# Routing weights laid out over partitions by DMA in place of matrix products, in a cross-attention and mixture-of-experts kernel

### Which function is being tuned?

```python
x = x + einsum('etf,efh->eth', gelu(einsum('eth,efh->etf', layernorm(x), ctx)), ctx)
h = layernorm(x).reshape(2048, 128)
shared = silu(h @ ws_gate) * (h @ ws_up) @ ws_down
scores = sigmoid(h @ gate_w.T)
topk_w, topk_idx = top_k(scores, 2)
topk_w = topk_w / (topk_w.sum(-1, keepdims=True) + 1e-20) * 2.5
route = zeros((T, E)).at[arange(T)[:, None], topk_idx].set(topk_w)
eo = einsum('etm,emh->eth', silu(einsum('th,ehm->etm', h, w_gate)) * einsum('th,ehm->etm', h, w_up), w_down)
out = x + einsum('te,eth->th', route, eo) + shared
```

### What does the change do?

A group's routing weights are still transposed, but come as f32 in 16 rows (`routeT[E, 2, T]`, two buffers). Eight DMAs from the SP queue then fill `routes[:, s, :]`, each from two rows of `routeT`, each row 64 times. There is one buffer for each slot, so that a DMA of group g waits until the same slot of group g-1 has been used. `gated` is now written to `pR`, and `act` is its product with `routes`. The hardware loops are gone; group 0 goes through layer norms and attention in halves of two sequences, the gate and up weights of the first four slots are loaded and split ahead of the rest, and the order of the work on each engine is a written list.

```diff
@@ sync
+            def spread_route(g, s):
+                sp.wait_ge(rt_ok, g + 1)
+                if g >= 1:
+                    sp.wait_ge(act_ok, (g - 1) * SLOTS + s + 1)
+                sp.dma_start(routes[:, s, :], routeT[2 * s:2 * s + 2, g % 2, :].unsqueeze(1).to_broadcast([2, M, T])
+                             ).then_inc(ld_r[s], 16)
...
+            sp.dma_start(wraw[:, 0, 0:W0], w_gate[:, 0:W0]).then_inc(ld_w0[0], 16)
...
+            spread_route(0, 0)
+            spread_route(0, 1)
...
+            spread_route(2, 3)
+            store(0, 4, 1)
+            spread_route(2, 4)
...
@@ gpsimd
-            pool.tensor_copy(spread[0:RPARTS * E, :, :, :], spread16[0:RPARTS * E, :, :, :]).then_inc(spread_ok, 1)
@@ scalar
-                a.copy(routeT[:, :], pA[:, :]).then_inc(rt_ok, 1)
+                if g >= 2:
+                    for s in range(SLOTS):
+                        a.wait_ge(ld_r[s], 16 * (g - 1))
+                a.copy(routeT[:, g % 2], pA[0:E, :]).then_inc(rt_ok, 1)
@@ vector
+            def gate_up(n):
+                v.wait_ge(silu_ok, n + 1)
+                v.wait_ge(up_ps, n + 1)
...
+                    v.wait_ge(act_ok, n - 1)
+                v.tensor_tensor(pR[n % 2][:, :], pU[n % 2][:, :], silu_s[:, n % 2], ALU.mult).then_inc(gated_ok, 1)
...
+            def apply_route(n):
+                v.wait_ge(gated_ok, n + 1)
+                v.wait_ge(ld_r[n % SLOTS], 16 * (n // SLOTS + 1))
+                if n >= FBUF:
+                    v.wait_ge(actL_ok, n - FBUF + 1)
+                v.tensor_tensor(act[:, n % FBUF], pR[n % 2][:, :], routes[:, n % SLOTS], ALU.mult).then_inc(act_ok, 1)
@@ tensor
-                pe.matmul(pR[(k - 1) % 2][:, :], spread[:, k - 1].rearrange("e a m -> e (a m)"), routeT[:, :],
-                          start=True, stop=True).then_inc(r_ps, 1)
...
-            with pe.Fori(0, NG - 1) as g:
-                slots(g, True)
-            slots(NG - 1, False)
+            gate(0, W_G0, W_G0)
+            up(0, W_U0, W_U0)
+            gate(1)
+            attend_out(2)
+            gate(2, W_G, W_G)
+            gate(3)
+            route_transposes(0)
...
```

More of the change, by code:

```diff
@@ L197, in xattn_moe_kernel @@
         up_ps = sem("up_ps")
-        r_ps = sem("r_ps")
+        ld_r = [sem(f"ld_r{s}") for s in range(SLOTS)]
         silu_ok = sem("silu_ok")
@@ L210, in xattn_moe_kernel, with n_ev, cols @@
         st_out = sem("st_out")
[L212 to L222, removed]
+        def n_ev(g, half=1):
+            return half + 1 if g == 0 else g + 2
+        def cols(half):
+            return slice(half * HT, (half + 1) * HT)
+        W_SH, W_G0, W_U0, W_G, W_U, W_SHD, W_D = 1, 2, 3, 4, 5, 6, 7
         block = es.enter_context(nc.Block())
@@ L255, in _ @@
[L255 to L258, removed]
+            sp.dma_start(wraw[:, 2], w_down).then_inc(ld_w[2], 16)
+            spread_route(0, 0)
+            spread_route(0, 1)
+            spread_route(0, 2)
+            spread_route(0, 3)
+            spread_route(0, 4)
+            spread_route(0, 5)
+            spread_route(0, 6)
@@ L259, in _ @@
+            spread_route(2, 6)
+            spread_route(2, 7)
+            store(4, 8, 2)
+            spread_route(3, 0)
+            spread_route(3, 1)
+            spread_route(3, 2)
+            spread_route(3, 3)
+            spread_route(3, 4)
+            spread_route(3, 5)
+            spread_route(3, 6)
+            spread_route(3, 7)
+            store(8, 12, 3)
+            store(12, 14, 4)
+            store(14, 16, 5)
             sp.wait_ge(st_out, 16 * (NG + 1))
@@ L270, in chain, with constants, ln1_scales0 @@
                 pool.wait_ge(pool_seq, seq[0])
[L272 to L279, removed]
+            def constants():
+                chain(pool.memset(mhalf[:, :], -0.5))
+            def ln1_scales0(half):
+                b0, b1 = 2 * half, 2 * half + 2
+                pool.wait_ge(mv1_ok, n_ev(0, half))
+                chain(pool.tensor_scalar(ve1[:, b0:b1], mv1[:, b0:b1, 1], EPS, None, op0=ALU.add))
+                pool.tensor_tensor(rs1[:, b0:b1], ve1[:, b0:b1], mhalf[:, 0:2], ALU.pow).then_inc(rs1_ok, 1)
@@ L292, in w_lo @@
+            def w_lo(lo, raw, hi, which):
+                pool.wait_ge(whi_ok, which)
                 pool.tensor_tensor(lo, raw, hi.bitcast(f32), ALU.subtract).then_inc(wlo_ok, 1)
             def x_lo(g):
[L296 to L312, removed]
@@ new lines, in _ @@
+            sh_lo(0, wlo_ok, W_SHD)
+            w_lo(wL[:, 2], wraw[:, 2], wH[:, 2], W_D)
+            x_lo(1)
+            ln2_scales(2)
+            act_lo(0)
+            act_lo(1)
+            act_lo(2)
+            act_lo(3)
+            act_lo(4)
+            act_lo(5)
+            act_lo(6)
+            act_lo(7)
+            sh_lo(1, actL_ok, 8)
+            act_lo(8)
+            act_lo(9)
+            act_lo(10)
+            ln2_scales(3)
+            x_lo(2)
+            act_lo(11)
@@ new lines, in _ @@
+            act_lo(12)
+            act_lo(13)
+            act_lo(14)
+            act_lo(15)
+            sh_lo(2, actL_ok, 16)
+            act_lo(16)
+            act_lo(17)
+            act_lo(18)
+            x_lo(3)
+            act_lo(19)
+            act_lo(20)
+            act_lo(21)
+            act_lo(22)
+            act_lo(23)
+            sh_lo(3, actL_ok, 24)
+            act_lo(24)
+            act_lo(25)
+            act_lo(26)
+            act_lo(27)
+            act_lo(28)
+            act_lo(29)
@@ L479, in _ @@
-            with a.Fori(0, NG - 1) as g:
-                slots(g, True)
-            slots(NG - 1, False)
+            silu(2)
+            ln2_evac(1)
+            silu(3)
+            x_hi(1)
+            silu(4)
+            act_hi(0)
+            act_hi(1)
+            act_hi(2)
+            silu(5)
+            act_hi(3)
+            silu(6)
+            logit_silus(1)
+            act_hi(4)
+            silu(7)
+            ln2_apply(2, 0, 2)
+            sh_silu_(1, pU[0])
+            silu(8)
@@ new lines, in _ @@
+            route_evac(1)
+            act_hi(5)
+            ln2_apply(2, 2, 4)
+            act_hi(6)
+            silu(9)
+            sh_hi(1)
+            act_hi(7)
+            silu(10)
+            ln2_evac(2)
+            act_hi(8)
+            silu(11)
+            x_hi(2)
+            silu(12)
+            y_copy(0)
+            act_hi(9)
+            logit_silus(2)
+            act_hi(10)
+            silu(13)
+            act_hi(11)
+            silu(14)
+            silu(15)
+            silu(16)
@@ new lines, in _ @@
+            ln2_apply(3, 0, 2)
+            sh_silu_(2, pU[0])
+            route_evac(2)
+            ln2_apply(3, 2, 4)
+            act_hi(12)
+            act_hi(13)
+            act_hi(14)
+            act_hi(15)
+            silu(17)
+            silu(18)
+            ln2_evac(3)
+            sh_hi(2)
+            act_hi(16)
+            silu(19)
+            act_hi(17)
+            y_copy(1)
+            x_hi(3)
+            silu(20)
+            logit_silus(3)
+            act_hi(18)
+            silu(21)
@@ new lines, in _ @@
+            act_hi(19)
+            silu(22)
+            act_hi(20)
+            silu(23)
+            act_hi(21)
+            sh_silu_(3, pU[0])
+            route_evac(3)
+            act_hi(22)
+            silu(24)
+            act_hi(23)
+            sh_hi(3)
+            silu(25)
+            y_copy(2)
+            silu(26)
+            act_hi(24)
+            silu(27)
+            act_hi(25)
+            silu(28)
+            act_hi(26)
+            silu(29)
+            act_hi(27)
+            silu(30)
@@ L484, in _ @@
+            act_hi(28)
+            silu(31)
+            act_hi(29)
+            y_copy(3)
         @block.vector
@@ L527, in residual @@
             def residual(g):
[L528 removed]
+                v.wait_ge(att_ps, n_ev(g))
                 sl = xs[:, g * GB:(g + 1) * GB, :]
[L530 to L536 removed]
@@ L538, in ln2_aggregate, with ln2_stats, ln2_aggr @@
-            def ln2_aggregate():
-                for b in range(GB):
+                v.tensor_tensor(sl, o_bank[g][:, :].rearrange("s (b h) -> s b h", h=H), sl, ALU.add).then_inc(x1_ok, 1)
+            def ln2_stats(b0, b1):
+                v.wait_ge(x1_ok, n_ev(b0 // GB, (b0 % GB) // 2 if b1 - b0 == 2 else 1))
+                for b in range(b0, b1):
+                    last = v.bn_stats(st2[:, b, :], xs[:, b, :])
+                chain(last)
+            def ln2_aggr(b0, b1):
+                for b in range(b0, b1):
@@ new lines, in apply_route, with last_out_add @@
+            def apply_route(n):
[4 more added lines that the diff above has]
+                v.tensor_tensor(act[:, n % FBUF], pR[n % 2][:, :], routes[:, n % SLOTS], ALU.mult).then_inc(act_ok, 1)
+            def last_out_add(half):
+                g = NG - 1
+                for b in range(2 * half, 2 * half + 2):
+                    v.wait_ge(yt_ps, g + 1 + b)
```

(306 more changed lines are left out.)

835 lines of the change are left out of this document (378 added, 457 removed).

### Where does the old version spend its time?

One profiled execution on the slowest core, in us unless ns is written; L12 is line 12 of the kernel. 1 busy time (PEld: TensorE's weight loads), 2 busy tenths in 40 slices (PEclk: granted clock), 3 DMA queues, 4 the chain that ended last, 5 costly groups with the idle time before them and its releaser, 6 DMA issues.

```text
span 128.5 us, 1998 instructions
## 1 busy us (share of the span) xinstructions
PE 111.8 (87%) x530; PEld 88.4 (69%) x532; DVE 91.8 (71%) x272; ACT 66.3 (52%) x122; POOL 71.5 (56%) x80
## 2 busy tenths in 40 slices
PE   6763794699979999969999995999999699999991
PEld 2232783697758888657788884878888478888881
DVE  2785279864997699772987898369799854975612
ACT  4022836362569735447775443778554364736310
POOL 5357259380509889428079873524987625474610
PEclk9999779856999999999999999999999999999999
DMA  3889950000000000000020000002000000200002
GB/s 75 259 259 325 235 156 9 0 5 0 0 0 0 0 3 0 5 5 0 0 82 0 0 0 0 0 0 82 0 0 0 0 0 0 82 0 0 0 0 82
DMA packets 3142, 5.33 MB, mean 42 GB/s; under 512 B 630, under 2 KB 1654, under 8 KB 3136
## 3 DMA queue, kind: packets, MB, share of 16 engines
q1 hardware_dynamic: 3136, 5.27, 13.9%
HBM read 4.22 MB, written 1.05 MB: 41 GB/s over the span
## 4 chain that ended last, share of the span: by engine, by line
PE 53%; DVE 21%; issue 13%; DMA 6%; SPq 3%; ACT 2%; DVEq 1%
DMA wraw<-in_w_gate 6%; PE pU L771 4%; PE pU L773 4%; PE pU L772 4%; PE pR L802 4%; PE pG L771 3%; PE pR L743 3%; PE pG L773 3%; PE pG L772 3%; PE pA L758 3%; DVE xn L500 3%; PE pY L819 3%; PE pY L820 3%; PE pY L826 3%; DVE rparts L598 3%
## 5 line engine op out<-in xcount | busy, mean ns | idle before, releaser
L326 POOL TENSOR_TENSOR actL<-act,actH 128x512 fp32r<-128x512 f32 x30 | 38.7, 1290 | 30.3 <-ACT actH L418 29.8
L609 DVE TENSOR_TENSOR gated<-pU,silu_s 128x512 f32<-128x512 f32 x32 | 22.0, 690 | 18.1 <-PE pU L773 10.5
L412 ACT ACTIVATE silu_s<-pG 128x512 f32<-128x512 f32 x32 | 19.1, 596 | 23.0 <-PE pG L773 23.0
L617 DVE TENSOR_TENSOR act<-pR,gated 128x512 f32<-128x512 f32 x32 | 21.6, 684 | 1.4 <-PE pR L802 0.7
L418 ACT CAST actH<-act 128x512 fp32r<-128x512 f32 x30 | 18.4, 615 | 0.5
L771 PE MATMUL pG<-xH,wH 128*128 (+1 forms) x32 | 13.0, 406 | 0.0
L802 PE MATMUL pR<-routeT,spread 128*128 128x512 f32 x32 | 12.6, 398 | 0.3 <-issue 0.3
L771 PE MATMUL pU<-xH,wH 128*128 (+1 forms) x32 | 12.8, 401 | 0.0
L773 PE MATMUL pG<-xH,wL 128*128 (+1 forms) x32 | 12.7, 396 | 0.0
L773 PE MATMUL pU<-xH,wL 128*128 (+1 forms) x32 | 12.6, 394 | 0.0
L772 PE MATMUL pG<-xL,wH 128*128 (+1 forms) x32 | 12.6, 394 | 0.0
(11 more groups left out here) (120 smaller groups left out, 217.0 us busy)
## 6 DMA issues: line engine op xcount, KB each, us to landing
xs<-in_x SPq DMA_DIRECT2D x3, 256.0 KB, 4.9
out_dram<-xs SPq DMA_DIRECT2D x3, 256.0 KB, 2.2
wraw<-in_w_gate SPq DMA_DIRECT2D x1, 512.0 KB, 7.2
wraw<-in_w_up SPq DMA_DIRECT2D x1, 512.0 KB, 12.8
wraw<-in_w_down SPq DMA_DIRECT2D x1, 512.0 KB, 11.7
csT<-in_ctx_t SPq DMA_DIRECT2D x1, 462.0 KB, 9.2
cs<-in_ctx_kv SPq DMA_DIRECT2D x1, 462.0 KB
xs<-in_x SPq DMA_DIRECT2D x2, 128.0 KB, 2.7
```

Source lines behind the costliest of these rows:

```text
L326: pool.tensor_tensor(actL[:, i], act[:, i], actH[:, i].bitcast(f32), ALU.subtract).then_inc(actL_ok, 1)
L412: a.activation(silu_s[:, i], pG[i][:, :], ACT.Silu).then_inc(silu_ok, 1)
L609: v.tensor_tensor(gated[:, (k - 1) % GBUF], pU[i][:, :], silu_s[:, i], ALU.mult).then_inc(gated_ok, 1)
L617: v.tensor_tensor(act[:, j], pR[i][:, :], gated[:, (k - 1) % GBUF], ALU.mult).then_inc(act_ok, 1)
```

### What were the times without the change?

| | |
|---|---|
| median of 3 runs | 129.5 us (128.41 to 129.88) |
| profiled execution | 130.31 us, its span 128.5 us |
| mean granted TensorE clock | 0.96 |
| busy: PE, PEld | 111.8 us (87%), 88.4 us (69%) |
| busy: DVE, POOL, ACT | 91.8 us (71%), 71.5 us (56%), 66.3 us (52%) |
| the chain that ended last | PE 53%, DVE 21%, issue 13%, DMA 6%, SP queue 3% |
| DMA | 5.33 MB, of which 4.22 MB read from HBM; mean 42 GB/s |

### Faster or slower?

The kernel now needs 174.6% more time.

| | before | after |
|---|---|---|
| median | 129.03 us (128.41 to 129.88, 4 runs) | 354.24 us (353.69 to 355.82, 4 runs) |
| ratio, 95% interval | | 2.746 (2.729 to 2.763) |
| span of the profiled execution | 128.5 us | 354.0 us |
| mean granted TensorE clock | 0.96 | 0.686 |

The kernel takes 2.7 times as long. First the page of the kernel after: its span, the busy times, three lines of the 40 slices, the DMA queue, the chain that ended last, and two of the DMA issues.

A forecast was written before the change was run, and what follows sets the result against it. The prediction took the routing-weight DMAs, on two engines, as the bound: start near 37 us, 32 times 7.0 us is 223 us, some 7 us at the end, together 267 us. Predicted: 265 us, range 195 to 355.

The forecast's parts named there:

- the DMAs would become the bound and run back to back: Expert groups: the routing-weight transfers need 56 us per group against the 23.66 us in which TensorE gets through one.
- a transfer whose source has two outer rows would run on two DMA engines: Each 256 KB routing transfer is split by its two source rows: the same two engines every time, 64 packets each.
- the price of a transfer: One slot's routing transfer: 64 packets of 2 KB in a row at about 109 ns make 7.0 us.
- the sum: Whole kernel: first transfer near 37 us, 32 times 7.0 us is 223 us, some 7 us at the end; together 267 us.
- The 109 ns: Time per 2 KB packet, scaled by size from the earlier queue's 91 ns for a mean of 1.68 KB.
- this sharing: Routing transfers: both engines read the same two partitions, which could make packets slower; no figure, only a range reaching further up.
- The other terms: Start and end of the kernel: first transfer near 37 us, end after the last weights some 7 us.
- The upper end of the range, 355 us: Whole kernel: slowest time allowed for, set higher because both engines read the same two partitions.
- The way to the faster side that I named: Routing transfers: packets spread over all 16 engines, landing in time as 2.2 us stores do; faster by over 1%: chance 0.18.
- my 118 us for hidden transfers: Whole kernel if every slot's weights come in time: 129.5 us less 7.5 (products removed) and 4 (less idling, earlier start).

### Why was the prediction right on the outcome and too low on what a transfer costs?

The measured outcome, 354.2 us in place of 129.0, has one main cause: each of the 32 transfers of routing weights reads two neighbouring SBUF partitions, each 64 times, with two DMA engines at once, and these get 26.8 GB/s together. 256 KB take 9.79 us that way, where TensorE got through a slot of the expert stage in 23.66 / 8 = 2.96 us before. With the two source rows 64 partitions apart and nothing else changed in the transfers, the kernel took 213.7 us.

- That the DMAs would become the bound and run back to back, and that the kernel would get slower by far, was right. VectorE waited for the transfers ahead of each of its 32 products, 252.6 us in all, and 31 steps from product to product took 303.4 us of the 354.0 us span.
- That a transfer whose source has two outer rows would run on two DMA engines agrees with the trace: the DMA share was 0.12 of 16 engines through those 303 us. By the rule in the Trainium skill, page "DMA: Bandwidth & Descriptors", section "Why a DMA increments its semaphore by 16 and not by 1", it is two; and transfers from eight rows held a share of about 0.5, which is eight.
- The step that fell short is the price of a transfer: 64 packets in a row at 109 ns, 7.0 us a slot. It measured 9.79 us, or 153 ns a packet in the mean. The transfers took 12.4 + 303.4 = 315.8 us where the sum had 223; with the start 6 us earlier and an end of 7.2 us, that is 354.0 us in place of the sum's 267. The 109 ns were the mean of the loads and stores before, and the records of single 2 KB packets in the first 30 us of the kernel before agree (110 ns in the mean, 84 in the median), but such a mean is no price for two engines that read the same place. The forecast named this sharing, gave it no figure, and widened the range for it.
- The sharing turned out the dearer of two limits. With two engines as before, but the two source rows 64 partitions apart, a 2 KB packet took 87 ns in the median in place of 151, a slot 5.43 us, and the kernel 213.7 us. With one source row for each transfer, nearly all 16 engines were occupied (share 0.86), each packet took 1.09 us in the median, and the kernel still took 311.3 us. With both edits it took 207.4 us, 5.00 us a slot.
- The two engines that the forecast took as the bound are the milder limit: 24.5 GB/s each with their source rows apart, 49 together, or 5.3 us a slot. That is still more than TensorE's 2.96, so the DMAs would have bound the kernel without the sharing too. One spot gives 25 to 26 GB/s however many engines read it (in the stretches without overlap), and two spots gave 52.5 GB/s to 16 engines.
- The Trainium skill, page "SBUF — State Buffer", section "Door 1: The DMA port swizzle", groups partitions by DMA port, four neighbours (and the four that lie 32 above) on one, and gives 27.6 GB/s for a transfer that touches only one. The 24.7 to 26.8 GB/s here are 3 to 11% less, which agrees in the main, and so does 52.5 GB/s for two rows 64 apart with 16 engines, which by its formula have a port each. That the steps from product to product are long and short by turns, with two slots or four neighbouring rows as the period, fits its grouping by fours; that a row 32 above shares the port no run here shows.
- The other terms nearly held. The first transfer was issued at 31.0 us where I had 37, as the new order gets to the first weights earlier; the first product came 12.4 us later, one slow transfer and its landing; the end after the last product took 7.2 us where I had 7. The upper end of the range, 355 us, was set with the shared source in mind, but no number stands behind it. It held the median by 0.8 us, and one of the four runs, 355.82 us, lay outside; that is luck in good part.
- The way to the faster side that I named, packets over all 16 engines, was not enough as a condition, as the 311.3 us show; the source rows must be spread too. With each transfer reading 128 different rows (so without the routing weights) the kernel took 112.4 us, 13.4% under the kernel before; my 118 us for hidden transfers was too slow. Of these 17.5 us, some 7.5 are the products taken off TensorE at 0.23 us each. The first product with routing weights came 2.0 us earlier (35.8 against 37.8 us). The rest, some 8 us, I put down to the new order and the unrolled loops. The windows agree as far as they go: by 36 us TensorE had started 26 gate and up products of the experts in place of 12, at a granted clock of 0.95 in place of 0.86, and in the 64 us behind it idled 0.5 us in place of 3.0. No run took these apart. The two windows, first before, then with the 128 rows:

```profile
0.00:36.00 36.00, 26.32 (x128) 19.79 (x131) 24.40 (x99) 15.04 (x26) 18.16 (x31) 0.86 0.42 118
36.00:100.00 64.00, 60.99 (x289) 49.10 (x290) 51.14 (x146) 39.18 (x75) 41.17 (x40) 1.00 0.02 9
...
0.00:36.00 36.00, 27.10 (x151) 20.41 (x152) 26.36 (x110) 21.71 (x46) 20.42 (x36) 0.95 0.53 152
36.00:100.00 64.00, 63.51 (x298) 51.13 (x297) 56.19 (x136) 41.74 (x81) 45.29 (x41) 1.00 0.34 124
```

- The low clock is a consequence. TensorE's mean granted clock fell to 0.65 in the long stretch, between its two levels of 1.2 and 2.4 GHz, while the engine was busy for 108 of 303 us and waited for the rest; where the transfers kept up, it was 1.00 from 50 us on in the same order of work.

With eight copies of each row, four partitions apart, and eight engines for each transfer, the whole computation took 117.4 us, 10% less than before the change: the idea of the change was sound, and the place of its source rows, with the two engines that came of them, made it lose.

### What carries over to other kernels?

A broadcast from a few SBUF partitions by DMA has two limits, and the lower one holds. The first is where its source lies: count the separate spots it reads, at 25 to 27 GB/s each here (one pair of neighbouring partitions). The second is the number of engines that take part, at 24.5 GB/s each here in packets of 2 KB; it followed the outermost dimension (two source rows gave two engines, share 0.12; one row read 64 times gave nearly all, share 0.86). Hold the bytes over the lower rate against what the stage needs. More engines alone took a slot from 9.79 to 8.44 us, source rows apart alone to 5.43 us, and neither is enough for a stage that needs 2.96 us a slot; copies of the rows some partitions apart, read by eight engines, were.

### What did the runs show of the hardware that I had not expected?

- A high DMA share can be engines queueing for one source: 0.86 of 16 engines moved 34 GB/s, while 0.32 (from 50 to 70 us) moved 117 GB/s from 128 rows. Read the share beside the rate.
- The queue that issues pays as well. By the profile, issuing one of the 32 transfers took 0.52 to 15.7 us, 9.05 us in the median, and 0.56 us in the median where the transfers read 128 rows. A store of 256 KB behind them landed in 21.7 us, against 2.5 us there. The issues (ns min/median/max) of the kernel after and of the one that reads 128 rows, and the latter's stores:

```profile
L215 SPq DMA_DIRECT2D routes<-routeT x32: 523/9052/15671, 31.0 to 316.7; - x32
...
L215 SPq DMA_DIRECT2D routes<-wraw x32: 465/562/615, 31.3 to 93.4; - x32
...
out_dram<-xs SPq DMA_DIRECT2D x3, 256.0 KB, 2.5
```

- Two transfers of one row each, from rows 64 partitions apart, did run side by side: 52.5 GB/s together, against 31.1 GB/s with neighbouring rows.
- An engine with 2 KB packets from SBUF to SBUF has one pace as long as its source isn't shared: 24.5 GB/s for each of two engines, and up to 24.3 for each of 16 that read 128 rows.
